# Attention with a routed expert layer: the splitting of expert-matrix pieces moves from GpSimd to ScalarE and VectorE, and the last routing is staggered over nine turns

## The edit

The two splits of a piece leave GpSimd. ScalarE makes the high part ahead of each half of the second output copy (`oT_half(n, 1, half)`), VectorE the low part behind its own half. VectorE makes table steps of batch 7 in the same two places, so that the last of them comes in the third iteration before the rows are added; the load of expert 2 goes ahead of those of experts 3 and 4. GpSimd splits the value rows of the next group ahead of the first normalization of the next iteration. In the expert stage, the routing of a tile runs over nine turns instead of eight, and begins one turn earlier; the variance, the inverse root and the normalization get a turn each; the gate products alternate between two buffers; GpSimd issues the store of the turn before ahead of the routing's inverse root.

```diff
 # GpSimd, iteration
-        def split_piece(b, g, step):
-            ...
-            pool_round(pool, F.piece_hi[:, k], raw).then_inc(s_piece, 1)
-            wait_apart(pool, s_piece, 2 * number + 1, s_passed)
-            pool.tensor_tensor(F.piece_lo[:, k], raw, F.piece_hi[:, k].bitcast(F32), ALU.subtract).then_inc(s_piece, 1)
...
-            if job == "split":
-                for half in range(2):
-                    split_piece(b, g, 2 * g + half)
...
-            if kind != "end":
-                normalize(n + 4, 0)
             if kind in ("first", "group"):
 
                 wait_apart(pool, s_o, n + G, s_passed)
                 split_v(g + 1)
                 low_v(g + 1, it + 2)
+            if kind != "end":
+                normalize(n + 4, 0)
 # ScalarE, iteration
+        def high_piece(b, g, k):
+            number = (b - SPLIT_BATCHES[0]) * HKV + g
+            act.wait_ge(s_piece_in[k], 16 * (number + 1))
+            act.wait_ge(s_piece_out[k], 32 * (number + 1))
+            act.copy(F.piece_hi[:, k], F.piece_raw[:, k].rearrange("p (r e) -> p e r", e=NE)).then_inc(s_piece_hi, 1)
...
-            oT(n, 1, kind)
+            for half in range(2):
+                if job == "split":
+                    high_piece(b, g, half)
+                oT_half(n, 1, half, kind)
 # VectorE, iteration
+        def low_piece(b, g, k):
+            dve.wait_ge(s_piece_hi, 2 * ((b - SPLIT_BATCHES[0]) * HKV + g) + k + 1)
+            low(F.piece_lo[:, k], F.piece_hi[:, k], F.piece_raw[:, k].rearrange("p (r e) -> p e r", e=NE), s_piece_lo)
...
             oT(n, 1, 0, kind)
+            if job == "split":
+                low_piece(b, g, 0)
+            if job == "last" and g == 1:
+                table_sums_low(dve, E, table)
+            if job == "last" and g == 2:
+                table_behind(dve, E, table)
             oT(n, 1, 1, kind)
+            if job == "split":
+                low_piece(b, g, 1)
+            if job == "last" and g == 1:
+                table_sums_high(dve, E, table)
+            if job == "last" and g == 2:
+                table_experts(dve, E, table)
...
             if job == "last" and g == 2:
-                table_experts(dve, E, table)
+                table_numbers(dve, E, table)
...
-            if job == "last" and g < HKV - 1:
-                (table_sums_low, table_behind, table_numbers)[g](dve, E, table)
 # SyncE, last iteration
                 load_expert(1)
+                sp.wait_ge(E.s_tables, 1)
+                load_expert(2)
                 sp.wait_ge(s_q, NIT * G)
                 load_expert(3)
                 load_expert(4)
-                sp.wait_ge(E.s_tables, 1)
-                load_expert(2)
 # expert stage
-    B, FIRST_ROUTED, ROUTE_STEPS, FIRST_PAIR = SEGMENTS - 1, 4, 6, 11 * GROUP
+    B, FIRST_ROUTED, ROUTE_STEPS, FIRST_PAIR = SEGMENTS - 1, 3, 6, 11 * GROUP
...
 # GpSimd, turn j
             if j + GROUP < JT:
                 fetch(pool, R, E, j + GROUP)
+            if j:
+                send(j - 1)
+            u, step, some = paired(j)
+            if some and step == 3:
+                rstd_of(u)
             for tt, step in routed(j):
                 if step == 1:
                     route_rstd(pool, R, tt)
-            u, step, some = paired(j)
-            if some and step == 3:
-                rstd_of(u)
-            if j:
-                send(j - 1)
-            for tt, step in routed(j):
-                if step == 7:
+                if step == 8:
                     route_place(pool, R, tt)
 # VectorE, turn j
+        products = (R.product[0], R.product[2])
...
             for tt, step in routed(j):
+                if step == 0:
+                    route_variance(dve, R, tt)
+                if step == 2:
+                    route_normalize(dve, R, tt)
+                    route_logits(dve, R, tt, (0, 1), products)
+                if step == 3:
+                    route_logits(dve, R, tt, (2, 3, 4), products)
+                if step == 4:
+                    route_logits(dve, R, tt, (5, 6, 7), products)
                 if step == 5:
+                    route_best(dve, R, tt)
+                    route_chosen(dve, R, tt)
+                if step == 6:
                     route_shares(dve, R, tt)
-                if step == 6:
+                if step == 7:
                     route_ranked(dve, R, tt, B, BANK_RANK)
                     route_places(dve, R, tt, B)
-                if step == 0:
-                    route_variance(dve, R, tt)
-                if step == 1:
-                    route_normalize(dve, R, tt)
-                    route_logits(dve, R, tt, (0,), True)
-                if step == 2:
-                    route_logits(dve, R, tt, (1, 2, 3), True)
-                if step == 3:
-                    route_logits(dve, R, tt, (4, 5, 6), True)
-                if step == 4:
-                    route_logits(dve, R, tt, (7,), True)
-                    route_best(dve, R, tt)
-                    route_chosen(dve, R, tt)
```

More of the change, by code:

```diff
@@ L322, in __init__ @@
         self.s_chain = sem("route_chain")
+        self.s_stats = sem("route_stats_step")
         self.s_var = sem("route_var")
@@ L421, in build @@
         R.product.append(zone(32 * KB)("route_product_second", [P, DM]))
+        R.product.append(Space(nc, y_at, 4 * DM)("route_product_late", [P, DM]))
         E.place_late(arena(), zone(0, 32 * KB), Space(nc, gate_at, 4 * NE * DM), Space(nc, gate_at - 2 * KB, 2 * KB),
@@ L502, in route_ranks @@
     pe.matmul(R.psum[:, bank, 0:NE], ones[:], R.counts[segment][:], start=False, stop=True).then_inc(R.s_ranked, 1)
-CHAIN = 24
+CHAIN = 22
 def route_step(dve, R, tt, k, ins):
@@ L516, in route_variance @@
     dve.wait_ge(R.s_rows_in, 16 * (tt + 1))
-    route_step(dve, R, tt, 1, dve.bn_stats(R.stats[:], R.rows[:]))
-    route_step(dve, R, tt, 2, dve.bn_aggr(R.mean_var[:], R.stats[:]))
+    dve.bn_stats(R.stats[:], R.rows[:]).then_inc(R.s_stats, 1)
+    wait_apart(dve, R.s_stats, 2 * tt + 1, R.passed)
+    dve.bn_aggr(R.mean_var[:], R.stats[:]).then_inc(R.s_stats, 1)
+    wait_apart(dve, R.s_stats, 2 * tt + 2, R.passed)
     dve.tensor_scalar(R.var_eps[:], R.mean_var[:, 1:2], EPS, None, ALU.add).then_inc(R.s_var, 1)
@@ L525, in route_normalize, with route_logits @@
     dve.wait_ge(R.s_x1_ready, tt + 1)
-def route_logits(dve, R, tt, experts, alone=False):
+def route_logits(dve, R, tt, experts, products):
+    alone = len(products) == 1
     for e in experts:
-        dve.tensor_tensor_reduce(R.product[0 if alone else e % 2][:], R.rows[:], R.gate[:, e], 1.0, 0.0, ALU.mult, ALU.add,
+        dve.tensor_tensor_reduce(products[e % len(products)][:], R.rows[:], R.gate[:, e], 1.0, 0.0, ALU.mult, ALU.add,
                                  R.logits[:, e:e + 1]).then_inc(R.s_chain, 1)
         if e or alone:
-            wait_apart(dve, R.s_chain, tt * CHAIN + 2 + e + alone, R.passed)
+            wait_apart(dve, R.s_chain, tt * CHAIN + e + alone, R.passed)
 def route_best(dve, R, tt):
     step = lambda k, ins: route_step(dve, R, tt, k, ins)
-    wait_apart(dve, R.s_chain, tt * CHAIN + 10, R.passed)
-    step(11, dve.tensor_scalar(R.clipped[:], R.logits[:], 50.0, -50.0, ALU.min, ALU.max))
-    step(12, dve.max(R.best[:], R.clipped[:]))
+    wait_apart(dve, R.s_chain, tt * CHAIN + 8, R.passed)
+    step(9, dve.tensor_scalar(R.clipped[:], R.logits[:], 50.0, -50.0, ALU.min, ALU.max))
+    step(10, dve.max(R.best[:], R.clipped[:]))
     dve.tensor_tensor(R.gap[:, 0:1], R.best[:, 1:2], R.best[:, 0:1], ALU.subtract).then_inc(R.s_gap_ready, 1)
-    step(13, dve.max_index(R.best_at[:], R.best[:], R.clipped[:]))
-    step(14, dve.tensor_copy(R.expert[:], R.best_at[:, 0:2]))
+    step(11, dve.max_index(R.best_at[:], R.best[:], R.clipped[:]))
+    step(12, dve.tensor_copy(R.expert[:], R.best_at[:, 0:2]))
 def route_chosen(dve, R, tt):
@@ L553, in route_chosen @@
         last = dve.tensor_scalar(R.chosen[:, k], R.number[:], R.expert[:, k:k + 1], None, ALU.is_equal)
-    step(15, last)
+    step(13, last)
     dve.tensor_tensor(R.chosen[:, 2], R.chosen[:, 0], R.chosen[:, 1], ALU.add).then_inc(R.s_chosen_ready, 1)
@@ L561, in route_shares @@
     dve.wait_ge(R.s_gap_exp, tt + 1)
-    step(16, dve.tensor_scalar(R.share_sum[:], R.gap[:, 1:2], 1.0, None, ALU.add))
-    step(17, dve.reciprocal(R.share_sum[:], R.share_sum[:]))
+    step(14, dve.tensor_scalar(R.share_sum[:], R.gap[:, 1:2], 1.0, None, ALU.add))
+    step(15, dve.reciprocal(R.share_sum[:], R.share_sum[:]))
     dve.wait_ge(R.s_placed, 32 * (tt + 1))
@@ L574, in route_ranked @@
     wait_apart(dve, R.s_ranks_read, tt + 2, R.passed)
-    step(18, dve.tensor_tensor(R.counts[segment][:], R.counts[segment][:], R.chosen[:, 2], ALU.add))
+    step(16, dve.tensor_tensor(R.counts[segment][:], R.counts[segment][:], R.chosen[:, 2], ALU.add))
     for k in range(2):
-        step(19 + k, dve.tensor_tensor_reduce(R.product8[:, k], R.ranks[:], R.chosen[:, k], 1.0, 0.0, ALU.mult, ALU.add,
```

(63 more changed lines are left out.)

4 lines of the change are left out of this document (removed).

## What the kernel has to compute

```python
def _layernorm(x):
    return (x - mean(x)) / sqrt(var(x) + 1e-5)

# attention: x (8, 512, 512), 16 query heads, 4 key/value heads of 128, causal
q, k, v = x @ wq, x @ wk, x @ wv           # k and v repeated over groups of 4 heads
p = softmax(q k^T / sqrt(128) + causal)
x = _layernorm(x + (p v) @ wo)

# expert layer: 8 experts, the best 2 for each token
logits = clip(x @ gate_w.T, -50, 50)
top_w, top_idx = top_k(logits, 2)
rw = softmax(top_w)
weighted = (softmax(expert_atom_weights) @ atoms) * sigmoid(importance)   # (8, 4096)
# each expert's matrix is W plus its 4096 weighted entries at mask_idx
x = _layernorm(x + x @ W.T + segment_sum(x[:, cols] * (rw-mixture of weighted)))
```

## The kernel as it stood

| what | value |
|---|---|
| median of 3 runs | 2010.55 us (2008.26 to 2012.74) |
| the profiled execution, its own time | 2008.11 us |
| its span | 2006.3 us |
| PE (TensorE) busy | 1859.4 us, 93% |
| DVE (VectorE) busy | 1275.0 us, 64% |
| POOL (GpSimd) busy | 911.8 us, 45% |
| ACT (ScalarE) busy | 778.1 us, 39% |
| mean granted TensorE clock | 0.974 of full speed |

### Profiler output for the unedited kernel

The page is one execution under the profiler, slowest core; times in us unless marked ns, Lnnn a source line. Parts: engine busy times, 40 slices in busy tenths (PEclk is TensorE's granted clock), DMA queues, the critical chain, the costliest instruction groups (busy, mean ns, idle before and its releaser), DMA issues.

```text
span 2006.3 us, 33885 instructions
## 1 busy us (share of the span) xinstructions
PE 1859.4 (93%) x9525; PEld 1572.1 (78%) x9525; DVE 1275.0 (64%) x3786; ACT 778.1 (39%) x1985; POOL 911.8 (45%) x1204
## 2 busy tenths in 40 slices
PE   7899999999999999999999898989999998889991
PEld 7788888888888888888887777877778877768771
DVE  3445557775767677767766778577757774553444
ACT  1244444444444343443443333333434442323443
POOL 6366433333334334343434444444433233667764
PEclk9999999999999999999999999999999999989996
DMA  8453363334333433343336554445543348445777
GB/s 286 163 176 119 116 242 116 117 106 142 113 106 106 148 106 111 101 149 110 116 114 210 166 168 148 160 162 164 162 157 117 113 167 313 150 145 204 251 256 283
DMA packets 151974, 318.76 MB, mean 159 GB/s; under 512 B 18905, under 2 KB 62185, under 8 KB 140841
## 3 DMA queue, kind: packets, MB, share of 16 engines
q1 hardware_dynamic: 132320, 273.06, 39.6%
q0 software_dynamic: 19472, 43.49, 6.9%
HBM read 226.38 MB, written 90.12 MB: 158 GB/s over the span
## 4 chain that ended last, share of the span: by engine, by line
PE 67%; DVE 11%; issue 8%; ACT 3%; POOL 3%; DMA 3%; DVEq 1%; POOLq 0%; ACTq 0%; SPq 0%
PE psum L1263 18%; PE psum L1264 18%; PE psum L1265 18%; PE psum L1290 5%; ACT probs L1514 2%; PE psum L1909 2%; PE psum L1910 2%; PE psum L1911 2%; DVE pT_lo L1624 1%; DMA token_rows<-x,ids_now 1%; POOL expert_slots L486 1%; DVE route_expert L546 1%; PE psum L249 1%; DVE route_clipped L542 1%; DVE y_acc L1648 1%
## 5 line engine op out<-in xcount | busy, mean ns | idle before, releaser
L1152 POOL TENSOR_SCALAR probs<-probs,row_inv 128x128 f32<-128x128 f32 (+3 forms) x512 | 306.5, 630 | 710.6 <-DVE row_inv L1621 707.8
L1514 ACT ACTIVATE probs<-probs,neg_max 128x512 f32<-128x512 f32 (+3 forms) x512 | 282.4, 554 | 386.2 <-DVE neg_max L1613 384.1
L1263 PE MATMUL psum<-xT_hi,w_hi 128*128 128x512 f32 x640 | 254.0, 397 | 9.0 <-DVE qT_lo L1634 3.9
L1265 PE MATMUL psum<-xT_hi,w_lo 128*128 128x512 f32 x640 | 251.5, 393 | 0.0
L1264 PE MATMUL psum<-xT_lo,w_hi 128*128 128x512 f32 x640 | 251.3, 393 | 0.0
L1613 DVE CUSTOM_DVE_ANT_0 probs<-psum,causal 128x512 f32<-128x512 f32 (+3 forms) x512 | 223.4, 487 | 32.2 <-PE psum L1265 11.4
L1263 PE MATMUL psum<-wo_hi,oT_hi 128*128 128x512 f32 x512 | 205.7, 402 | 30.3 <-DVE y_acc L1648 25.4
L1624 DVE TENSOR_TENSOR pT_lo<-psum,pT_hi 128x512 fp32r<-128x512 f32 (+1 forms) x384 | 206.5, 593 | 21.2 <-ACT pT_hi L1524 21.1
L1263 PE MATMUL psum<-kT_hi,qT_hi 128*128 128x512 f32 (+3 forms) x512 | 176.5, 345 | 33.4 <-DVE qT_lo L1634 32.0
L1265 PE MATMUL psum<-wo_hi,oT_lo 128*128 128x512 f32 x512 | 201.3, 393 | 0.0
L1264 PE MATMUL psum<-wo_lo,oT_hi 128*128 128x512 f32 x512 | 201.1, 393 | 0.0
(11 more groups left out here) (199 smaller groups left out, 4088.2 us busy)
## 6 DMA issues: line engine op xcount, KB each, us to landing
w_hi<-split_qk_weights SPq DMA_DIRECT2D x140, 256.0 KB, 2.7
w_lo<-split_qk_weights SPq DMA_DIRECT2D x140, 256.0 KB, 3.0
wo_hi<-split_out_weights SPq DMA_DIRECT2D x28, 1024.0 KB, 4.9
wo_lo<-split_out_weights SPq DMA_DIRECT2D x28, 1024.0 KB, 7.0
expert_weights_hi_lo<-split_expert_weights SPq DMA_DIRECT2D x8, 2048.0 KB, 14.4
x_in<-in_L_attn_x_dram SPq DMA_DIRECT2D x8, 1024.0 KB, 7.0
expert_weights<-fill_sb SPq DMA_DIRECT2D x4, 2048.0 KB, 7.8
attn_residual<-y_acc SPq DMA_DIRECT2D x8, 1024.0 KB, 4.6
```

The source lines that it names most:

```text
L1152: last = pool.tensor_scalar(p, p, row_inv[:, buf, i:i + 1], 1.0, ALU.mult, ALU.mult)
L1263: pe.matmul(dst, hi_s, hi_m, start=start, stop=False)
L1265: return pe.matmul(dst, lo_s, hi_m, start=False, stop=stop)
L1514: last = act.activation(probs[:, buf, a:a + w], probs[:, buf, a:a + w], ACT.Exp, bias=neg_max[:, buf, i:i + 1], scale=-1.0, accum_out=row_ ...
```

## Expected

The prediction took TensorE to bound the kernel and subtracted 42 us (splitting batches), 8 us (expert stage) and 3 us (earlier weights) from 2010.5 us, giving 1957 us, range 1943 to 1974 us.

## Measured

Run time went down by 2.9%.

The changed kernel takes 1951.95 us (median of 4 runs, 1949.53 to 1953.6). The kernel before took 2009.4 us beside it; the ratio is 0.9712, with a 95% interval of 0.9692 to 0.9732, so it is 57.5 us or 2.9% faster. The profiled execution has a span of 1951.7 us at a mean granted clock of 0.978 (before 2006.3 us, 0.974).

What follows compares the result with a forecast made beforehand.

Steps and rivals of the forecast that it cites:

- The loss in the splitting batches: In the two or so splitting batches: slower TensorE progress than in scattering batches loses about 46 us.
- Its cause: Splitting iterations: 10.7 us of pieces on GpSimd delay normalization, VectorE's qT_lo comes late, TensorE waits about 4 us in each.
- The step that failed: Splitting batches: moving pieces to ScalarE and VectorE, where they have room, gains 42 of the 46 us lost.
- The strongest way to the other side: Strided pieces on VectorE delay low parts and added rows 5 us or more per iteration; near 2015 us; slower 0.02.
- The estimate of one to two us for a piece: Splitting batches: each piece takes one to two us on ScalarE and on VectorE, hidden under the value matmuls.
- The expert stage: Expert stage: staggered routing removes about half of 14.2 us of token_rows waits and some slow clock, gaining 8 us.
- The last batch: Loading expert 2 earlier lets the output weights come earlier, gaining about 3 of the 4.8 us of waits.

## Looking back

### Why the prediction was right in its time and wrong in its main step

**The time** was forecast at 1957 us (1943 to 1974) and came out at 1951.95 us. The total is right by luck, as its terms are not: the forecast was 42 us in the splitting batches, 8 in the expert stage, 3 from the earlier load of weights (in the last batch), nothing elsewhere; the spans show 12.4, 12.0, 15.4, and 15.1 in the scattering batches. In one stage it had 29.6 us too much, in the others 31.5 us too little.

**The main cause, which the prediction left out.** The largest single part of the gain came from an edit to which the prediction gave nothing: GpSimd splits the value rows of the next group ahead of the normalization instead of behind it. On the kernel before alone, this edit gave 29.5 us of the 57.5 (1980.66 us against 2010.2); taken out of the changed kernel, it cost 21.1 us. (The other parts, each undone alone in the changed kernel, cost 7.6 us for the pieces, 7.1 for the table steps and the load order, and 15.1 for the last routing.) Behind the normalization, the low part (1.29 us on GpSimd) ran while VectorE did the routing's small steps; a product of 128x8 elements then lasted up to 1.28 us instead of 0.17. The routing, the next maxima and the added rows followed late, and TensorE waited about 1.2 us for y_acc in three iterations of a scattering batch, 3.5 us in all, most of the 3.8 us that such a batch gained (195.1 to 191.3 us). With this edit alone TensorE's waits for y_acc over the whole span fell from 25.4 to 2.1 us, and the longest of these products was 0.17 us. The prediction looked for GpSimd's weight in its busy time and in what waits for its results, and not in what it does to VectorE while both run.

**The loss in the splitting batches** was sized well: 46 us by the prediction, 45.8 by the batch ends (436.0 us for two, against 390.2 for two scattering ones). **Its cause was read wrong.** The prediction said that the normalization of the probabilities comes late behind the pieces on GpSimd. But TensorE has no wait for normalized probabilities anywhere in the kernel before. Here are stretches of the timelines of GpSimd, then of VectorE and TensorE, in one iteration of that kernel (start us, length us):

```profile
1301.69 2.11 POOL L889 TENSOR_SCALAR piece_hi<-piece_raw 128x1024 fp32r<-128x1024 f32 x1
1303.98 2.84 POOL L1182 TENSOR_TENSOR piece_lo<-piece_raw,piece_hi 128x1024 fp32r<-128x1024 f32 x1 [0.18 <-POOL piece_hi L889]
```

```profile
1301.89 0.17 DVE L543 MAX8 route_best<-route_clipped 128x8 f32<-128x8 f32 x1
1302.20 1.61 DVE L544 TENSOR_TENSOR route_gap<-route_best 128x1 f32<-128x1 f32 x1
...
1304.11 2.74 DVE L546 CAST route_expert<-route_best_at 128x2 f32<-128x2 uint32 x1
1307.06 0.69 DVE L1634 SCALAR_TENSOR_TENSOR qT_lo<-psum,qT_hi 128x512 fp32r<-128x512 f32 x1 [0.22 <-DVE route_expert L546]
...
1307.89 0.49 PE L1263 MATMUL psum<-kT_hi,qT_hi 128*128 128x512 f32 x1 [3.79 <-DVE qT_lo L1634]
```

A copy of 2 elements for each partition lasts 2.74 us and ends at 1306.85, when GpSimd's piece_lo ends (1303.98 + 2.84 = 1306.82); route_gap ends at 1303.81 with piece_hi (1303.80). qT_lo comes right behind, and TensorE had waited 3.79 us for it. The same is seen in all eight splitting iterations: route_gap takes 1.60 to 1.62 us and route_expert 2.74 to 2.75 us, against a median of 0.16 and 0.17 us. The Trainium skill, page "SBUF — State Buffer", section "SBUF: two separate sides", states that GpSimd shares one pair of ports with VectorE as an exclusive lock, held for a whole instruction, and that VectorE needs this pair only in a 2-port mode or with two inputs from SBUF. The trace agrees as far as it goes: the held ones end within 0.03 us of GpSimd's instruction, and MAX8, with one input, began 0.20 us into piece_hi and kept its 0.17 us. In which mode the held copy ran, no trace shows.

**The step that failed: "I count 42 of the 46 us as gained."** The splitting batches gained 12.4 us, and 4.8 of these came from the value rows. With the pieces put back on GpSimd in the changed kernel, it took 7.6 us more, no more than that. The wait for qT_lo did go, but another stood behind it: SyncE issues the load of the routing's rows behind the stores of two split pieces and the loads of two new ones (3 MB in all), and VectorE, in its order, stands up to 4.4 us for the rows, 24.3 us in six times; TensorE then waits up to 5.2 us for y_acc, and the clock over a splitting stretch is 0.94. With that load moved ahead of the piece traffic in three of four iterations, and nothing else, the changed kernel took 1919.34 us instead of 1951.95, and the two splitting batches 388.6 us instead of 423.6: 35 us more were there, behind a transfer's place in its queue. The prediction asked what the pieces hold up on GpSimd, and not what the next wait of VectorE would be.

**The strongest way to the other side**, that strided pieces on VectorE cost 5 us or more in each iteration, did not come about. The estimate of one to two us for a piece was low (2.28 us on ScalarE, 2.19 on VectorE, 2.39 and 2.95 on GpSimd before), yet with the rows loaded first a splitting batch takes only 3 us more than a scattering one (194.3 against 191.3), so they are nearly hidden.

**The expert stage** was forecast at 8 us, by GpSimd standing in the routing ahead of the gathers. The mechanism was right and the size too small: with the last routing put back, the kernel took 15.1 us more, GpSimd stood three times for the routing's variance (10.4 us, before 10.6, in the changed kernel not at all), TensorE waited 14.5 us for gathered rows instead of 4.2, and the clock over 100 us of the routing was 0.93 instead of 1.00. The stage as a whole gained only 12.0 us, as it also has the new pause of 4.9 us told below. The term left out most of what the clock gives back and took away only half of the waits, where most went.

**The last batch** was forecast at 3 us, for the earlier weights. TensorE's wait for the output weights fell by 3.1 us (4.8 to 1.7), but the batch gained 15.4. The value rows alone gave it 5.0. With the table steps and the load order of before, it took 11.8 us more, though the whole kernel only 7.1, as the expert stage was 6.0 us shorter, without a pause of 4.9 us at its first product. The table steps and the load order were undone together, so their shares are open; the prediction gave the moved table steps nothing.

### What to carry to other kernels

When a tiny VectorE instruction (a few elements for each partition) shows a maximum ten times its median, look at what GpSimd runs at that time: where an elementwise GpSimd instruction stands among VectorE's small steps can cost TensorE much of its own length (here 3.8 us for the four of 1.29 us in a scattering batch), and moving it to a stretch where VectorE reads PSUM or stands idle may be worth more than moving it to another engine (each undone alone here, the order cost 21.1 us and the engine 7.6). When one wait of the bottleneck is removed, ask what the same engine waits for next in its order; here a small load (256 KB) queued behind 3 MB of other transfers took over nearly all of what the removed wait had cost. A total that comes out right proves none of its terms: cut the span by a recurring instruction and compare stage by stage.

### What the runs showed of the hardware

- VectorE's instructions on a few elements in SBUF were held by GpSimd's elementwise instructions until these ended: 2.74 us instead of 0.17 for a copy of 128x2, 1.61 instead of 0.16 for a difference of 128x1, 1.28 instead of 0.17 for a product of 128x8 with a sum. Not all are held: MAX8 on 128x8, begun 0.20 to 0.26 us into a GpSimd instruction of about 2.1 us, kept its 0.17 us in all eight splitting iterations. It goes the other way too: in the changed kernel v_lo on GpSimd, 1.29 us as a rule, lasted up to 3.14 us, in the splitting iterations where it began just behind VectorE's piece_lo.
- A piece of 128x1024 elements, read with a stride of eight, takes 2.28 us on ScalarE, 2.19 us on VectorE with two inputs from SBUF, and 2.39 (one input) or 2.95 us (two inputs) on GpSimd.
- Short pauses of TensorE come with a lower granted clock behind them: a splitting batch with four pauses of 3.5 to 4.1 us (kernel before) or three of 4.5 to 5.2 us (changed) has a clock of 0.95 to 0.96 over its length, and with these pauses gone the same work has 1.00. Behind one such pause of the changed kernel, from 1301.0 to 1305.5 us, the clock was at the lower of its two levels (1.2 GHz of 2.4) until about 1310 us, though TensorE was busy again all the time from 1305.5 us:

```profile
1304.00:1306.00 2.00, 0.51 (x1) 0.50 (x2) 1.60 (x6) 0.00 (x0) 0.84 (x2) 0.50 0.01 4
1308.00:1310.00 2.00, 2.00 (x6) 1.52 (x6) 1.13 (x4) 0.00 (x0) 0.03 (x1) 0.50 0.01 1
1312.00:1314.00 2.00, 2.00 (x14) 1.83 (x13) 2.00 (x6) 0.47 (x3) 0.00 (x0) 1.00 0.00 0
```
